# First expert stage in chunks of 128 with shared remainders, and another start, in a one-core two-layer kernel

**Trace summary.** The page is one execution under the profiler, slowest core; times in us unless marked ns, Lnnn a source line. Parts: engine busy times, 40 slices in busy tenths (PEclk is TensorE's granted clock), DMA queues, the critical chain, the costliest instruction groups (busy, mean ns, idle before and its releaser), DMA issues. The chain is left out here.

```text
span 844.7 us, 14858 instructions
## 1 busy us (share of the span) xinstructions
PE 739.4 (88%) x4706; PEld 563.0 (67%) x4706; DVE 679.5 (80%) x1471; ACT 439.3 (52%) x897; POOL 452.4 (54%) x421
## 2 busy tenths in 40 slices
PE   1246758989999999899999999999999999999987
PEld 0134435767777677777777778767777788787755
DVE  2477889999989889988899988988998868665554
ACT  1233445456454644556366646564656544655344
POOL 2047958948844565357753775657646683210122
PEclk9987558999999899999999999999999999999999
DMA  7355541231131104101131113111311110000000
GB/s 159 82 102 146 136 122 45 46 59 42 34 63 38 29 14 70 34 20 36 24 68 29 26 36 61 35 23 26 57 38 27 26 29 1 1 5 1 1 5 4
DMA packets 68784, 38.05 MB, mean 45 GB/s; under 512 B 44998, under 2 KB 64852, under 8 KB 68196
## 3 DMA queue, kind: packets, MB, share of 16 engines
q1 hardware_dynamic: 67549, 34.08, 19.2%
q10 hardware_dynamic: 1159, 3.04, 1.3%
HBM read 12.44 MB, written 1.57 MB: 17 GB/s over the span
## 5 line engine op out<-in xcount | busy, mean ns | idle before, releaser
L1296 POOL TENSOR_TENSOR sb_acc<-sb_acc,sb_prod 128x512 f32<-128x512 f32 x256 | 338.3, 1343 | 119.0 <-DVE sb_prod L1081 118.6
L926 ACT ACTIVATE sb_hid<-ps_h 114x512 f32<-114x512 f32 (+1 forms) x256 | 152.7, 597 | 198.4 <-PE ps_h L655 171.6
L1169 DVE TENSOR_TENSOR sb_hid<-ps_h,sb_hid 114x512 f32<-114x512 f32 (+1 forms) x256 | 175.0, 684 | 63.1 <-PE ps_h L666 43.6
L1081 DVE TENSOR_TENSOR sb_prod<-ps_t,sb_hy 128x512 f32<-128x512 f32 x256 | 171.6, 680 | 17.7 <-PE ps_t L565 14.4
L564 PE MATMUL ps_t<-sb_bd,sb_hx 128*128 128x512 f32 x288 | 139.0, 482 | 19.9 <-DMA sb_hx<-sb_hat_lo 12.3
L565 PE MATMUL ps_t<-sb_bd,sb_hx 128*128 128x512 f32 x288 | 122.6, 426 | 0.0
L665 PE MATMUL ps_h<-sb_xh,sb_w3s 128*114 128x256 f32 x384 | 111.0, 311 | 7.5 <-DVE sb_hid L1169 7.0
L654 PE MATMUL ps_h<-sb_xh,sb_w1s 128*114 128x256 f32 x384 | 109.6, 308 | 2.7 <-ACT sb_hid L926 1.8
L683 PE MATMUL ps_y<-sb_hid,sb_w2s 114*64 114x256 f32 x768 | 100.6, 391 | 1.9 <-DVE sb_hid L1169 1.6
L1305 POOL TENSOR_TENSOR sb_sums<-sb_sums,sb_yg 128x256 f32<-128x256 f32 x64 | 47.0, 735 | 100.3 <-DVE sb_yg L1183 99.6
L666 PE MATMUL ps_h<-sb_xl,sb_w3s 128*114 128x256 f32 x384 | 99.1, 280 | 0.0
(11 more groups left out here) (191 smaller groups left out, 1384.3 us busy)
## 6 DMA issues: line engine op xcount, KB each, us to landing
sb_hx<-sb_hat_hi SPq DMA_DIRECT2D x144, 64.0 KB, 2.0
sb_hx<-sb_hat_lo SPq DMA_DIRECT2D x144, 64.0 KB, 2.0
sb_bd<-sb_bd SPq DMA_DIRECT2D x8, 512.0 KB, 4.3
sb_attn<-in_w1T SPq DMA_DIRECT2D x16, 171.0 KB, 3.5
sb_attn<-in_w3T SPq DMA_DIRECT2D x16, 171.0 KB, 3.5
sb_bd<-values SPq DMA_DIRECT2D x128, 8.0 KB, 1.8
sb_w2s<-in_w2T ACTq DMA_DIRECT2D x4, 342.0 KB
sb_attn<-in_u1T SPq DMA_DIRECT2D x4, 256.0 KB, 3.7
```

Of the source, the lines that this page charges most:

```text
L926: af(hid[0:ch, g % RING, :], hb[0][0:ch, :], ACT.Silu).then_inc(s_act_s, 1)
L1081: v.tensor_tensor(o.rearrange("p (g y c) -> p g y c", g=GH, y=H), tb[h][:, :].rearrange("p (g y c) -> p g y c", g=GH, y=H), w, ALU.mult).t ...
L1169: v.tensor_tensor(h, hb[1][0:ch, :], h, ALU.mult).then_inc(s_dve_hid, 1)
L1296: g.tensor_tensor(acc[:, t, h, :], acc[:, t, h, :], prod[:, a % PR, :], ALU.add).then_inc(s_pool_acc, 1)
```

**Old kernel.**

| what | before |
|---|---|
| median of 3 runs | 849.35 us (843.93 to 849.67) |
| the profiled execution's own time | 846.65 us |
| span of that execution | 844.7 us |
| PE busy | 739.4 us (88%), 4706 matmuls |
| DVE busy | 679.5 us (80%) |
| ACT busy | 439.3 us (52%) |
| POOL busy | 452.4 us (54%) |
| mean granted TensorE clock | 0.956 |

**Reference program.**

```python
x = x + _L0_conv_ref(_ln_c(x), ...)      # deformable convolution, 9 taps, 8 groups
t = _to_tokens(x)
t = t + _L0_ffn_ref(_ln_t(t), ...)
x = _from_tokens(t, x)
x = x + _L1_conv_ref(_ln_c(x), ...)      # linear attention, 8 heads of 32
t = _to_tokens(x)
t = t + _L1_ffn_ref(_ln_t(t), ...)       # 16 experts, hidden size 128
...
def _L0_ffn_ref(x, router_w, w1, w2, w3):
    ...
    h1 = jnp.einsum('nc,ehc->neh', flat, w1)       # 8 experts x 682 x 64
    h3 = jnp.einsum('nc,ehc->neh', flat, w3)
    h = jax.nn.silu(h1) * h3
    y = jnp.einsum('neh,ech->nec', h, w2)
    out = jnp.einsum('ne,nec->nc', gates, y)       # the two best of 8, computed for all
```

**Patch.**

- Hidden rows of the first stage: 5 chunks of 128 for each expert, and the 42 remaining rows of three experts together in one remainder of 126 rows (the last has two experts, 84 rows). An image has 22 steps there: 20 of two full chunks, one with two remainders, one with a single remainder. The down-matmuls stay 48 per image; those of a remainder read all its rows, against weights that are zero for the other experts' rows. A tile `rest_hid` holds the remainders; the ring has 4 buffers.
- Pieces of the up-weights are loaded once, on 64 partitions, into one of 4 staging tiles; ScalarE rounds straight into the weight tile, VectorE subtracts into the other half of it. The w1 and w3 pieces have their high parts on opposite halves.
- Loads of down-weights, selection and qkv move from ScalarE's queue at the start to SyncE's, between the pieces. The values' gather and copy are done per half of the groups, for the first image in two queues.
- The order of all steps in WEAVE is another on every engine (strings not shown).

```diff
-E0, HID0, CH0 = 8, 682, 114
-CPE0 = -(-HID0 // CH0)
-E1, CH1 = 16, 128
+E0, HID0 = 8, 682
+FULL0, REST = HID0 // P, HID0 % P
+TRIO = P // REST
+RESTS = -(-E0 // TRIO)
+CPE0 = FULL0 + 1
+REST_COL = 2 * FULL0 * P
+E1, CH1 = 16, P
 NC0, NC1 = E0 * CPE0, E1
 EP0, EP1 = E0 // 2, E1 // 2
-J0, J1 = EP0 * CPE0, EP1
+UPS0 = [(p, c) for p in range(EP0) for c in range(FULL0)]
+UPS0[FULL0:FULL0] = [("rest", 0)]
+UPS0[-FULL0:-FULL0] = [("rest", 1)]
+J0, J1 = len(UPS0), EP1
 J = J0 + J1
+D0, D1 = EP0 * CPE0, EP1
 SUMS0, SUMS1 = EP0 - 2, EP1 - 2
 GB0, GB1 = EP0 // 2, EP1 // 2
-RING = 5
+RING = 4
 HX = 2
 HR2 = 1
 SETS = 22
 CP = C + 2
 PAIR_PIECES = 4
-SCATTER = 16 * 2 * G
+SCATTER = 16 * 2 * GH
...
+def rest_rows(r):
+
+    return min(TRIO, E0 - TRIO * r) * REST
+
+
+def rest_rounds(part):
+
+    return [r for r in range(RESTS) if r // 2 == part]
+
+
+def kind(j):
+
+    return UPS0[j] if j < J0 else ("one", j - J0)
+
+
+def ring_tables():
+
+    slots, released = {}, []
+    for n, m in BLOCKS:
+        for n, j in block_steps(n, m):
+            if kind(j)[0] != "rest":
+                slots[n, j] = len(released)
+                p, c = kind(j)
+                released.append(nth_down(n, p * CPE0 + c if m == 0 else D0 + c) + 1)
+    return slots, released
...
-    return [("router_hi",)] + [("piece", j) for j in range(PAIR_PIECES)] + [("selection",)] + [
-        ("piece", j) for j in range(PAIR_PIECES, n_pieces)]
+    out = [("router_hi",)]
+    for p in range(EP0 + 1):
+        out += [("piece", j) for j in range(PAIR_PIECES * p, min(PAIR_PIECES * (p + 1), n_pieces))] + [("down_weights", p)]
+        out += [[("load_selection",), ("selection",)], [], [], [("load_qkv",)], []][p]
+    return out
...
-        w1s = sb("w1s", [P, NC0 * CH0], f32r)
-        w3s = sb("w3s", [P, NC0 * CH0], f32r)
-        w2s = sb("w2s", [CH0, NC0, C])
+        w1s = sb("w1s", [P, E0 * HID0], f32r)
+        w3s = sb("w3s", [P, E0 * HID0], f32r)
+        w2s = sb("w2s", [P, NC0, C])
...
+        xn1 = sb("xn1", [P, TT * 2 * C])
+        vh, vl = (xn1[:, i * TT * C:(i + 1) * TT * C].bitcast(f32r) for i in range(2))
...
-        stage = [attn[:, 2 * i:2 * i + 2, :].rearrange("p a n -> p (a n)") for i in range(2)]
+        stage = [attn[i % 2 * C:i % 2 * C + C, i // 2 * 2:i // 2 * 2 + 2, :].rearrange("p a n -> p (a n)") for i in range(4)]
         sel32 = yg[0:CP, 0:4, :].rearrange("p a n -> p (a n)")
-        stage_hi = [gb1[:, i * EP1 // 2:(i + 1) * EP1 // 2, :].rearrange("p a n -> p (a n)").bitcast(f32r) for i in range(2)]
...
+        def full_col(e):
+            return e * FULL0 * P + (E0 * REST if e >= 2 else 0)
+
+        def hidden(n, j):
+            if kind(j)[0] != "rest":
+                return hid[:, SLOT[n, j] % RING, :], P, 2 * PIX
+            rounds = rest_rounds(kind(j)[1])
+            rows = rest_rows(rounds[0])
+            return rest_hid[0:rows, rounds[0]:rounds[-1] + 1, :].rearrange("p r n -> p (r n)"), rows, len(rounds) * PIX
...
-                if j >= 2:
-                    sp.wait_ge(s_dve_w, j - 1)
-                for r in range(2):
-                    sp.dma_start(stage[j % 2][C * r:C * r + C, 0:cols], src).then_inc(s_stage[j % 2], 16)
-
-            def scatter(n):
-                if n == 0:
-                    sp.wait_ge(s_set, SETS)
+                if j >= 4:
+                    sp.wait_ge(s_dve_w, j - 3)
+                sp.dma_start(stage[j % 4][:, 0:cols], src).then_inc(s_stage[j % 4], 16)
...
+                for half in range(1 if n == 0 else NH):
+                    for i in range(2):
+                        for e in range(GH):
+                            sp.dma_start(*value_block(n, half, i, e)).then_inc(s_bd[half], 16)
+
+            def second_rows(n, half):
+                sp.wait_ge(s_bd[half], SCATTER * (n + 1))
+                sp.dma_start(bd[n % 2][HR:P, :, half, :].bitcast(f32), bd[n % 2][0:HR, :, half, :].bitcast(f32)).then_inc(s_copy[half], 16)
...
+            def weights(j, m):
+                p, c = kind(j)
+                if p == "rest":
+                    return [(REST_COL + r * TRIO * REST, rest_rows(r)) for r in rest_rounds(c)]
                 if m == 0:
-                    p, c = divmod(j, CPE0)
-                    chunks = [(2 * p + e) * CPE0 + c for e in range(2)]
-                else:
-                    chunks = [2 * (j - J0) + e for e in range(2)]
-                return m, ch, wa, wb, chunks
+                    return [(full_col(2 * p + e) + c * P, P) for e in range(2)]
+                return [((2 * c + e) * P, P) for e in range(2)]
+
+            def up(n, j, w, bank):
+                m = 0 if j < J0 else 1
+                for e, (o, ch) in enumerate(weights(j, m)):
+                    d = bank[0:ch, e * PIX:(e + 1) * PIX]
+                    mm(d, w[m][:, o:o + ch], xh[m][n % len(xh[m])][:, :], start=True, stop=False)
+                    last = mm(d, w[m][:, o:o + ch], xl[m][n % len(xl[m])][:, :], start=False, stop=True)
+                return last
...
+            def down(n, i):
+                m = 0 if i < D0 else 1
+                e = EP_AT[n, m] + pair_of(i) - m * EP0
+                if n == 0 and (i == D0 or (m == 0 and is_first(i))):
+                    pe.wait_ge(s_down[min(pair_of(i), EP0)], 16)
+                if m == 0 and is_last(i):
+                    parts = []
+                    for z in range(2):
+                        x = 2 * pair_of(i) + z
+                        at = x // TRIO
+                        parts.append((w2s[0:rest_rows(at), x * CPE0 + FULL0, :], rest_hid[0:rest_rows(at), at, :]))
+                    pe.wait_ge(s_dve_hid, nth(n, UPS0.index(("rest", at // 2))) + 1)
+                else:
+                    j = UPS0.index(divmod(i, CPE0)) if m == 0 else J0 + i - D0
+                    g = SLOT[n, j] % RING
+                    at = [(2 * pair_of(i) + z) * CPE0 + i % CPE0 if m == 0 else 2 * (i - D0) + z for z in range(2)]
+                    parts = [((w2s, u3s)[m][:, at[z], :], hid[:, g, z * PIX:(z + 1) * PIX]) for z in range(2)]
+                    pe.wait_ge(s_dve_hid, nth(n, j) + 1)
+                if is_first(i) and e:
                     pe.wait_ge(s_dve_yg, e)
-                if j == 0 and n >= 2:
+                if i == 0 and n >= 2:
                     pe.wait_ge(s_act_out, n - 1)
-                if j == J0 and n == B - 1:
+                if i == D0 and n == B - 1:
                     pe.wait_ge(s_act_out, n)
-                for z in range(2):
-                    last = mm(yb[z * C:(z + 1) * C, 0:PIX], w2[0:ch, chunks[z], :], hid[0:ch, g % RING, z * PIX:(z + 1) * PIX],
-                              start=is_first(j), stop=is_last(j))
+                for z, (w, t) in enumerate(parts):
+                    last = mm(yb[z * C:(z + 1) * C, 0:PIX], w, t, start=is_first(i), stop=is_last(i))
                 last.then_inc(s_pe_dn, 1)
 
...
-            for p in range(EP0):
-                c = slice(2 * p * CPE0, 2 * (p + 1) * CPE0)
-                act.dma_start(w2s[:, c, :], A["w2T"][:, c, :]).then_inc(s_down[p], 16)
-            act.dma_start(qkv[:, :], A["qkv"]).then_inc(s_ld_qkv, 16)
-            act.dma_start(u3s[:, :, :], A["u3T"]).then_inc(s_down[EP0], 16)
+
+            def scatter_first(n):
+                act.wait_ge(s_vd, 32)
+                act.wait_ge(s_set, SETS)
+                for half in range(1, NH):
+                    for i in range(2):
+                        for e in range(GH):
+                            act.dma_start(*value_block(n, half, i, e)).then_inc(s_bd[half], 16)
...
-                _src, cols, _dst = pieces[j]
-                act.wait_ge(s_stage[j % 2], 32 * (j // 2 + 1))
-                if j >= 2:
-                    act.wait_ge(s_dve_w, j - 1)
-                af(stage_hi[j % 2][:, 0:cols], stage[j % 2][:, 0:cols], ACT.Copy).then_inc(s_act_whi, 1)
+                _src, cols, dst = pieces[j]
+                act.wait_ge(s_stage[j % 4], 16 * (j // 4 + 1))
+                af(dst[j % 2 * C:j % 2 * C + C, :], stage[j % 4][:, 0:cols], ACT.Copy).then_inc(s_act_whi, 1)
 
...
-                ch = CH0 if j < J0 else CH1
-                g = nth(n, j)
-                act.wait_ge(s_pe_h1, g + 1)
-                if g >= RING:
-                    act.wait_ge(s_pe_dn, g - RING + 1)
-                af(hid[0:ch, g % RING, :], hb[0][0:ch, :], ACT.Silu).then_inc(s_act_s, 1)
+                act.wait_ge(s_pe_h1, nth(n, j) + 1)
+                if kind(j)[0] == "rest":
+                    if n >= 1:
+                        act.wait_ge(s_pe_dn, D_AT[n - 1, 0] + (D0 - CPE0 if kind(j)[1] == 0 else D0))
+                elif SLOT[n, j] >= RING:
+                    act.wait_ge(s_pe_dn, RELEASED[SLOT[n, j] - RING])
+                h, rows, cols = hidden(n, j)
+                af(h, hb[0][0:rows, 0:cols], ACT.Silu).then_inc(s_act_s, 1)
...
-                v.scalar_tensor_tensor(out=dst, in0=stage_hi[j % 2][:, 0:cols], scalar=negb[:, 0:1],
```

(141 more changed lines are left out.)

114 lines of the change are left out of this document (53 added, 61 removed).

**After the run.** Change in run time: -2.8%.

| what | before | after |
|---|---|---|
| median of 3 runs | 849.35 us (843.93 to 849.67) | 821.72 us (821.59 to 823.29) |
| ratio, 95% interval | | 0.9716 [0.9681, 0.975] |
| profiled execution's own time | 846.65 us | 823.29 us |
| span of that execution | 844.7 us | 821.4 us |
| PE busy | 739.4 us, 4706 matmuls | 725.1 us, 4546 matmuls |

The kernel is 2.8% faster by the ratio, which is 24 us beside the 846 us that the kernel before took in the 28 runs beside the experiments; the medians of the three runs here are 27.6 us apart. 160 matmuls are gone, as counted from the diff. The mean granted clock is as good as the same, 0.956 and 0.954, so a higher clock is not the cause.

A forecast was written before the change was run, and what follows sets the result against it. The prediction took PE and DVE to share the limit in the middle of the kernel, with neither full at the start. 849 - 14 (expert stage) - 8 (start) is 827; it predicted 826 us, range 808 to 843.

The forecast's parts named there:

- The size of the expert stage: First expert stage: 160 fewer up-matmuls save 19 us of PE, fewer products 13.7 us of DVE; 14 us reach the end.
- The step that did not hold by itself: Expert stage: as both PE and DVE get shorter, nearly all of the smaller sum, 14 us, counts on the path.
- the forecast's 14 us: Expert stage: the smaller of the PE and DVE savings, counted nearly whole as time off the path.
- The new order: Order of steps on the engines: may lose or gain a few us.
- The start: Kernel start: weight pieces loaded once, gather over two queues; first tap some 5 us earlier, 8 us in all.
- The way to the other side: Expert steps: ring of 4 and remainders make each of 176 steps wait 0.15 us more, 26 us, giving 853 us.

**Why the prediction was right, and what it had wrong.**

The change took 27.6 us off the medians of three runs (849.35 to 821.72 us). By the ratio, 0.9716, it took 24 us off the 846 us that the kernel before took in the experiments. Two gains make it up, one measured on top of the other. The new start alone, with chunks and later order of before, took 836.6 us: 9.4 us. The wider chunks and the step order that goes with them give the rest, 15 us. So the main cause is the expert stage: fewer steps together with lists made for them. With 2.5 steps of dead work put back into each image of the changed kernel, nothing else altered, it took 841.2 us, 19.5 us more. But the two gains are not independent. With the wider chunks and the new later order, and the loads, gather and early order of before, the kernel took 846.2 us, no gain at all. The stage's 15 us were measured only with the new start in place.

- The size of the expert stage. The prediction took 160 matmuls at their distance of 0.12 us (19 us of PE) and 2.5 products per image at 684 ns (13.7 us of DVE) and let 14 us reach the end. Counts and durations came out (4706 to 4546 matmuls; DVE's products 175.0 to 162.3 us), and the stage as a whole gave 15 us. The reading that mattered was to price a matmul by the distance of the starts, not by its busy time.
- The step that did not hold by itself: that freed time of PE and DVE falls nearly whole on the path because both get shorter. With part of that work taken out of the kernel before (two steps of an image nearly emptied, a third halved; some 12 us of PE and 10.4 us of DVE's products), its order untouched, 6.2 us came off; with the new start but the old order, 6.5 us (836.6 to 830.1). That is about half. Every engine runs a fixed list of steps, and where a step can go sooner it still waits for its place. One such place is seen in the kernel with the new start and the old later order: its first product was not started before 129.84 us, as DVE had small steps of the gates ahead of it, and PE waited 3.0 us for it; the changed kernel has the product first, at 125.04 us. That the forecast's 14 us agrees with the 15 us is in part luck, since it left the new order out of them.
- The new order. The prediction left it at "a few us" either way. The kernel with the start and the emptied steps but the old order took 830.1 us, 8 us above the changed kernel. Order, ring of 4 and chunk layout together are worth at most that, since 64 matmuls of 16 columns, 6 to 8 us of PE, and 2.5 us of DVE's products were still in it. Which of the three it is, is not shown. The order isn't good by itself either: with the old amount of work in it, the kernel took 841.2 us, more than the 836.6 us of the old order with the same start and that work. The old amount was there as steps done twice, which hold their banks longer, so this comparison is a bound and no clean price.
- The start. Predicted were 5 us at the first tap and 8 us in all; measured are 7.1 us at the first tap (47.65 to 40.6 us) and 9.4 us at the end. The prediction named the matmul at 58.3 us as the first tap, which is a misreading of the timeline: it is the 13th matmul of the taps, and the first is at 47.65 us.
- The way to the other side, 0.15 us more of waiting at each of 176 steps through the smaller ring and the remainders, did not come. No down-matmul of the changed kernel is listed as waiting for a remainder; two up-matmuls waited until a remainder's product had freed their bank, 3.3 us in all. ScalarE's idle time behind the down-matmuls, where a full ring would show, grew from 25.4 to 41.3 us over 224 steps, on an engine that is busy 53% of the span.

Left open: why the kernel with the new expert stage and the old start took 846.2 us, 24 us more than the changed kernel, when the start is worth 9.4 us in the old order. Its first product comes 13.4 us later, and some 10 us more time passes behind image 0's first stage than in the changed kernel. The order of the later steps was made with the early ones in their new places, and the lists of this kernel were joined by hand at each engine's first expert step; neither is shown to be the reason.

**What to carry to other kernels.**

Where every engine follows a fixed list, price removed work twice: by the distance between starts on the engine that does it, and by whether the list around it is redone. Emptied in the old list, 2.5 steps of an image gave 6 us for some 12 us of PE; doubled in the new list, they cost 19.5 us for 19 us of PE. The two edits are not mirror images, so the contrast is rough. A chunk that fills all 128 partitions costs the same as one of 114 (0.12 us between matmuls, 685 and 683 ns for the product), so putting the remainders of several experts into one chunk takes work away at no price seen in these rows. And test two gains in both sequences: here the new start gave 9.4 us alone, and the new expert stage nothing without it. Short DMAs in a row cost issue time in front of everything behind them in the same queue (16 of them 7.7 to 8.6 us): look at what stands behind them first.

**What the runs showed that was not expected.**

- A matmul cut from 256 to 16 columns freed almost nothing of PE: such matmuls started 0.10 to 0.12 us apart, those of 256 columns 0.12 us. A step emptied in this way is not a step removed.
- One misplaced gather at 52 us, 8.6 us of issue time, moved the end of an 840 us kernel by 4.3 us: the new start alone took 840.9 us with that gather ahead of the third tap's weights and 836.6 us with it behind them. Nothing later took the delay up.
- The granted clock between 50 and 100 us was 0.60 in the changed kernel and 0.81 in the same kernel with the work put back, where the two do the same steps, and the first product came at 125.0 and 125.8 us. There PE waits for transfers and DVE, and its clock (between the levels of 1.2 and 2.4 GHz) made no difference that can be seen.
